# Edge and scan stage of a graph and expert kernel: one part of the distances per step, payload product set between the row products, the tiles of a slot in three places

## The diff under test

In the even step of a slot the vector engine now makes that same slot's scores (before: the next slot's, in the odd step), and the payload product moves from behind the even scan to the odd step, between the `bb` product and the `cc` product. The `bb` buffer is released ahead of the `cc` product. TensorE does the first four distances in the even step and the last three in the odd step. A slot's seven sums go in three places: tiles 0 and 1 in its odd step, 2 to 4 in the next even step, 5 and 6 in the next odd step. ScalarE's order follows. Targets and segments are loaded by their own slot, so the padding slot of `tc_d` and its store go, and so do the scores made ahead of the loop.

```diff
-    load_targets(g + 1, slot + 1)
-    load_segments(g + 1, slot + 1)
+    load_segments(g, slot)
+    load_targets(g, slot)
 # TensorE, step n
-    if n % 2:
-        sum_tiles(g, range(0, 2))
-    else:
+    late = (g - 1) % GPC if g or not first else None
+    if n % 2 == 0:
         distances(g, LEFT)
     inputs(i, n + 1)
+    if n % 2:
+        distances(g, RIGHT)
+        if late is not None:
+            sum_tiles(late, LAST)
     c.wait(hc_r)
     outputs(i, n)
-    if n % 2 == 0:
-        distances(g, RIGHT)
     add_state(n - 1)
     if n % 2:
-        sum_tiles(g, range(2, 4))
-    elif n or not first:
-        sum_tiles((g - 1) % GPC, RIGHT)
+        sum_tiles(g, FIRST)
+    elif late is not None:
+        sum_tiles(late, MIDDLE)
 # ScalarE, step n
-    if n % 2:
-        leave(t0 + g * GRP, g, range(0, 2))
-        weights((g + 1) % GPC)
-        leave(t0 + g * GRP, g, range(2, 4))
+    if n % 2 == 0:
+        masks(g, LEFT)
+        weights(g)
+        if late is not None:
+            leave(t0 + (g - 1) * GRP, late, MIDDLE)
     else:
-        masks(g, LEFT)
+        if late is not None:
+            leave(t0 + (g - 1) * GRP, late, LAST)
         masks(g, RIGHT)
-        leave(t0 + (g - 1) * GRP, (g - 1) % GPC, RIGHT)
+        leave(t0 + g * GRP, g, FIRST)
 # VectorE, step n (q = n % 2)
-    if q:
-        at = scores(i + 1 if nxt == 0 else i, nxt)
+    if q == 0:
+        at = scores(i, g)
     dbx = u * bb
     if q:
-        at = leaky(nxt, at)
+        weigh(g)
+    else:
+        at = leaky(g, at)
+    ch.after(dbx_at)
+    dve.sem_inc(bb_f, 1)
     read((n - 1) % NS, first)
-    if q:
-        exponents(nxt, at)
-    ch.after(dbx_at)
-    dve.sem_inc(bb_f, 1)
+    if q == 0:
+        exponents(g, at)
     scan
-    if q == 0:
-        weigh(g)
```

More of the change, by code:

```diff
@@ L685, in _ @@
             sp.wait_ge(tc_r, 1)
-            sp.dma_start(A["tc_d"][0:EP].rearrange("(p c) h -> p c h", p=P), tc[:, :, :]).then_inc(tw, 16)
-            sp.dma_start(A["tc_d"][EP:EP + SLOT].rearrange("(p c) h -> p c h", p=2), tc[0:2, 0:SLOT // 2, :]).then_inc(tw, 16)
+            sp.dma_start(A["tc_d"].rearrange("(p c) h -> p c h", p=P), tc[:, :, :]).then_inc(tw, 16)
             sp.wait_ge(sw, 32)
-            sp.wait_ge(tw, 32)
+            sp.wait_ge(tw, 16)
         @block.gpsimd
@@ L1079, in edges_and_scan @@
     LEFT, RIGHT = range(0, 4), range(4, GRP)
+    FIRST, MIDDLE, LAST = range(0, 2), range(2, 5), range(5, GRP)
     with ExitStack() as ctx:
@@ L1161, in _ @@
             load_chunk(0)
-            load_targets(0, 0)
-            load_segments(0, 0)
             c.turn()
@@ L1266, in sum_tiles @@
                     c.wait(pm_r)
-                    c.wait(mask_r, 2)
                 for k in tiles:
+                    if k in (LEFT[0], RIGHT[0]):
+                        c.wait(mask_r)
                     c.wait(ep_f[k % EB])
@@ L1320, in _ @@
             add_state(NS - 1)
-            sum_tiles(GPC - 1, RIGHT)
+            sum_tiles(GPC - 1, MIDDLE)
+            sum_tiles(GPC - 1, LAST)
             c.wait(yT_r)
@@ L1324, in _ @@
                 out_rows(a)
-            c.wait(seg_l[0], 16)
             c.turn()
@@ L1400, in body @@
                         prepare(i + 1, 0, last)
-                    if n % 2:
-                        leave(t0 + g * GRP, g, range(0, 2))
-                        weights((g + 1) % GPC)
-                        leave(t0 + g * GRP, g, range(2, 4))
-                    else:
-                        masks(g, LEFT)
+                    late = (g - 1) % GPC if g or not first else None
+                    if n % 2 == 0:
[3 more added lines that the diff above has]
+                            leave(t0 + (g - 1) * GRP, late, MIDDLE)
+                    else:
+                        if late is not None:
+                            leave(t0 + (g - 1) * GRP, late, LAST)
                         masks(g, RIGHT)
-                        if n or not first:
-                            leave(t0 + (g - 1) * GRP, (g - 1) % GPC, RIGHT)
+                        leave(t0 + g * GRP, g, FIRST)
                     if n in (4, 6) and not first:
@@ L1413, in _ @@
             prepare(0, 0, None)
-            weights(0)
             turn()
             chunks(act, body, turn)
-            leave(ET - GRP, GPC - 1, RIGHT)
+            leave(ET - GRP, GPC - 1, MIDDLE)
+            leave(ET - GRP, GPC - 1, LAST)
             for a in range(2):
@@ L1495, in body @@
                     q = n % 2
-                    nxt = (g + 1) % GPC
-                    if n == NS - 1:
-                        ch.after(highest)
-                    if q:
-                        at = scores(i + 1 if nxt == 0 else i, nxt)
+                    if q == 0:
+                        at = scores(i, g)
                     if n == 0:
@@ L1512, in body @@
                             dve.sem_inc(da_f, 1)
+                        ch.after(dbx_at)
+                        dve.sem_inc(bb_f, 1)
                         read((n - 1) % NS, first)
-                    if q:
-                        exponents(nxt, at)
+                    else:
+                        ch.after(dbx_at)
+                        dve.sem_inc(bb_f, 1)
+                    if q == 0:
+                        exponents(g, at)
                     if n == NS - 2:
                         ch.mark(dve.tensor_tensor(emax[:, :, :, :], emax[:, :, :, :], z[:, :, :, :], ALU.max))
-                        highest = ch.n
-                    ch.after(dbx_at)
-                    dve.sem_inc(bb_f, 1)
                     c.wait(da_r, 3 if first and n < 2 else 4)
@@ L1535, in turn @@
                 c.turn()
-            at = leaky(0, scores(0, 0))
-            exponents(0, at)
-            turn()
             chunks(dve, body, turn)
@@ L1545, in _ @@
             c.wait(da_r, 4)
-            c.wait(w_r)
             c.turn()
@@ L2515 @@
     "keys_d": ((2, NP), F32), "rank_d": ((NP,), I32), "first_d": ((ET,), I32), "v_d": ((EP, HEADS), F32),
-    "tc_d": ((EP + SLOT, 2 * HEADS), F32), "xs_d": ((NP, D), F32), "dbs_d": ((96, NP + TC), BF16),
+    "tc_d": ((EP, 2 * HEADS), F32), "xs_d": ((NP, D), F32), "dbs_d": ((96, NP + TC), BF16),
     "dtu_d": ((P, NCH + 1, 4, TC), F32), "szq_d": ((P, NCH, 4, TC), F32), "agg_d": ((EP, ROW), F32),
```

## What the kernel has to compute

```python
e = leaky_relu(s_src[src] + s_tgt[tgt], 0.2)
exp_e = exp(e - max(e))
denom = segment_sum(exp_e, tgt)
attn = exp_e / (denom[tgt] + 1e-16)
agg = segment_sum(proj[src] * attn[:, :, None], tgt)        # edges are sorted by target
...
dA = exp(dt[:, :, None] * A)                                # 256 channels x 16 states
dBx = (dt * xc)[:, :, None] * Bm[:, None, :]
h = dA_t * h + dBx_t ; y_t = h @ C_t                        # scan over the nodes
```

## Baseline

| what | value |
|---|---|
| time, median of three | 4173.88 us |
| the profiled execution, its own time | 4188.69 us |
| its span | 4186.9 us |
| VectorE busy, whole span | 2606.1 us (62%) |
| TensorE matmul busy, whole span | 2536.6 us (61%) |
| GpSimd busy, whole span | 2180.0 us (52%) |
| ScalarE busy, whole span | 1295.7 us (31%) |
| gathers of the payload, first and last start | 1105.7 and 2546.5 us |
| the weighted payload product, count and mean | 112, 2000 ns |
| the scan, count and mean | 224, 2025 ns |

### One profiled run, no edit

How to read it: one execution, slowest core, us unless ns; L and a number is a source line. 1 busy time by engine, 2 the same in 40 slices (tenths; PEclk the granted TensorE clock), 3 DMA queues, 4 the chain that set the end, 5 groups by cost and what they waited for, 6 DMA issues and landing times. The chain is left out here.

```text
span 4186.9 us, 41851 instructions
## 1 busy us (share of the span) xinstructions
PE 2536.6 (61%) x10306; PEld 1627.9 (39%) x10306; DVE 2606.1 (62%) x4222; ACT 1295.7 (31%) x3084; POOL 2180.0 (52%) x1698
## 2 busy tenths in 40 slices
PE   3332321167477777777878775276767308999822
PEld 2221100023144444444444443155545207888711
DVE  7774893388688888788787883477776400000166
ACT  1110000165455555555455552122222002222200
POOL 0003567122488878777777783666664271111264
PEclk8665555588689888888888888687777658999955
DMA  1216202333466656566565565322232326666543
GB/s 57 64 62 190 115 1 68 139 127 128 141 178 185 174 170 178 165 177 173 168 171 168 168 172 123 79 66 67 62 90 60 101 100 206 213 204 214 175 147 114
DMA packets 444975, 561.08 MB, mean 134 GB/s; under 512 B 153014, under 2 KB 383597, under 8 KB 434033
## 3 DMA queue, kind: packets, MB, share of 16 engines
q0 software_dynamic: 69840, 229.37, 19.3%
q1 hardware_dynamic: 241364, 196.07, 15.7%
q10 hardware_dynamic: 133696, 134.92, 9.8%
HBM read 328.54 MB, written 231.66 MB: 134 GB/s over the span
## 5 line engine op out<-in xcount | busy, mean ns | idle before, releaser
L1193 POOL DMA_INDIRECT run_pay<-table,run_ids x798 | 1130.7, 1417 | 288.7 <-issue 229.3
L1270 PE MATMUL run_ep<-run_pay,run_mask 128*128 128x260 f32 x1568 | 482.1, 441 | 67.6 <-ACTq L1375 64.9
L1261 PE MATMUL run_ys<-run_hc,k_ident 128*128 128x448 f32 x896 | 490.7, 683 | 1.4 <-issue 1.4
L1522 DVE TENSOR_TENSOR_SCAN run_hh<-run_da,run_dbx 128x898 f32<-128x898 f32 x224 | 453.5, 2025 | 0.1
L1270 PEld LDWEIGHTS run_ep<-run_pay,run_mask 128*128 128x128 f32 x1568 | 340.3, 223 | 273.4 <-issue 208.4
L1374 ACT ACTIVATE run_ob<-run_ep 128x260 f32<-128x260 f32 x784 | 300.6, 383 | 460.3 <-PE run_ep L1270 413.7
L2300 DVE COPY exp_xT<-exp_tr 128x512 f32<-128x512 f32 x64 | 44.3, 692 | 567.8 <-PE exp_tr L2232 564.1
L1505 DVE TENSOR_TENSOR run_dbx<-run_u,run_bb 128x896 f32<-128x896 f32 x224 | 242.9, 1085 | 243.4 <-PE run_bb L1234 238.1
L1351 ACT ACTIVATE run_da<-run_dt,run_a_neg 128x448 f32 (+1 forms) x450 | 273.2, 654 | 0.0
L1261 PEld LDWEIGHTS run_ys<-run_hc,k_ident 128*128 128x128 f32 x896 | 191.2, 225 | 146.7 <-issue 129.9
L1480 DVE TENSOR_TENSOR run_hc<-run_hh,run_cc 128x896 f32<-128x896 f32 x224 | 242.2, 1081 | 1.5 <-DVEq L83 1.5
(11 more groups left out here) (332 smaller groups left out, 4830.3 us busy)
## 6 DMA issues: line engine op xcount, KB each, us to landing
agg_d<-run_ob ACTq DMA_DIRECT2D x112, 910.0 KB, 4.8
disp_d<-ord_zero SPq DMA_DIRECT2D x16, 1024.0 KB, 29.2
exp_xt<-disp_d SPq DMA_DIRECT2D x64, 256.0 KB, 6.0
eout_d<-exp_yo ACTq DMA_DIRECT2D x64, 256.0 KB, 2.1
dtu_d<-min_dtu SPq DMA_DIRECT2D x15, 896.0 KB, 3.5
run_pay<-table,run_ids POOLq DMA_INDIRECT x798
szq_d<-min_szq SPq DMA_DIRECT2D x14, 896.0 KB, 4.4
run_szq<-szq_d SPq DMA_DIRECT2D x14, 896.0 KB, 4.8
```

Source lines behind the costliest of these rows:

```text
L1193: pool.indirect_dma_start(pay[:, g % RING, k, :], None, A["table"], bass.IndirectOffsetOnAxis(ids[:, g % GPC, k:k + 1], 0)).then_inc(gat[g ...
L1261: mm = pe.matmul(ys[:, h, 0:TC], K.ident[:, :], hc[:, n % KEPT, h, :], start=(n == 0), stop=(n == NS - 1))
L1270: pe.matmul(ep[:, k % EB, 0:ROW], mask[:, g % 2, k, :], pay[:, g % RING, k, :], start=True, stop=True).then_inc(ep_r, 1)
L1522: ch.mark(dve.tensor_tensor_scan(hh[:, q, :, :].rearrange("p a t -> p (a t)"), da[:, q, :, :].rearrange("p a t -> p (a t)"), dbx[:, q, :, ...
```

## On the chip

The edit cost 1.3% of the run time.

The changed kernel takes 4220.3 us, median of four (4215.8 to 4244.14), against 4172.39 us before; the ratio is 1.0133, with a 95% interval of 1.0097 to 1.0169. It is slower by 48 us. The profiled execution itself took 4244.14 us (before: 4188.69), its span is 4242.4 us. Both profiled executions are thus longer than the medians, by 24 and 16 us, so figures of the profile are compared with each other only.

What follows compares the result with a forecast made beforehand. VectorE (waiting for `bb`) and GpSimd share the stage's limit; afterwards GpSimd's held gathers set the pace, 20 to 155 us more over 112 slots, 50 taken: 4,224 us, range 4,105 to 4,300.

Steps and rivals of the forecast that it cites:

- That TensorE would stop holding VectorE: In this stage, most of VectorE's 238 us wait for `bb` behind TensorE should go; then GpSimd sets the pace.
- That a gather which meets a scan or the payload product is held until it ends: GpSimd gathers: one starting inside scan or payload product lasts until about 0.75 us after it ends, 2.61 and 1.68 us.
- That the distance between two long operations sets the cost: Payload product and scans: about 1.0 us apart, under the 1.25 us between free gathers, so each holds a gather.
- The sum: GpSimd stalls 4.1 to 5.4 us a slot; slot 12.9 to 14.1, not 12.7; 20 to 155 us more, 50 taken.
- The way to the other side: GpSimd's stalls stay at 3.3 us, it runs at 1,346 us, 64 us come back, 4,110 us; faster 0.33.

## Review

### Why the prediction was right

**The main cause.** The change moved the payload product from directly behind the even scan to one operation behind it, and there it holds up GpSimd's gathers; the mean gather went from 1426 to 1572 ns. 784 gathers at 146 ns more are 114 us. By the trace it is the product alone: it lengthened a gather by 0.74 us in the mean before and by 1.68 after, while the two scans together cost 2.6 us a slot in both kernels. With the product and its neighbour, the `cc` product, exchanged and nothing else changed, the mean gather is 1428 ns, that of before, and the time 4135.85 us instead of 4220.3.

**That TensorE would stop holding VectorE: right, and worth little.** The prediction had the change remove VectorE's wait for the row `bb`, after which GpSimd would set the pace. The wait, 238.1 us of a stretch of 1,410 us, is gone. But VectorE now waits 245.1 us for gathers in a stretch of the same length. The wait changed its name because GpSimd was nearly full before: only 59 us of its idle time was a full ring (43.3 us ahead of gathers and 15.6 ahead of the copies of row numbers, which the prediction left out), and this reserve is all that a faster VectorE could use while the gathers stay as long. In the changed kernel it is used up (GpSimd works or steps to its next gather in 1403.2 of 1,410 us), which gives back part of the 114 us: idle time per gather fell from 364 ns (273.8 us over 753) to 304 ns (221.1 over 727), times 784 some 47 us, and the copies with their wait take some 16 us less. The balance, some 51 us more, compares with 55.5 us between the two profiled spans and 48 us between the medians.

**That a gather which meets a scan or the payload product is held until it ends: right.** The prediction read it from single lines of the trace. Over the whole stretch it holds without exception: each of the 317 gathers over 1.1 us in the changed kernel ends 0.75 to 0.85 us after the end of such an operation, or, for 7 of them, of an addition at the end of a chunk. That the end of the operation is what lets the gather go is shown by cutting the product in two. With the product in its new place but issued as two operations the pair still takes 2.09 us, and yet the gather that starts 0.16 us into it lasts 1.74 us instead of 2.67, and the kernel takes 4092.71 us. The gathers' transfers and VectorE's bytes are the same.

The Trainium skill, "SBUF — State Buffer", section "Who interferes with whom", says that a VectorE instruction with two inputs in SBUF contends with a GpSimd instruction that reads SBUF; the section "Summary: rules for kernel authors" of the same page of the Trainium skill has the one that issues second blocked until the first finishes. The traces agree, with gathers of 2.55 to 2.67 us across operations of 2.02 us, and 0.95 us beside the `bb` and `cc` products, which have one input in PSUM. The Trainium skill, in the section "Who interferes with whom", also tells of a probe in which a tensor_tensor did not stall a DMA; here the payload product, a tensor_tensor, stalls an indirect DMA by 1.7 us, and the measurement decides for this kernel.

**That the distance between two long operations sets the cost: right, with a wrong figure in it.** The prediction set the distance, about 1.0 us, against the 1.25 us from one free gather to the next. But after the end of a long operation the held gather ends in some 0.76 us and the next one starts 0.30 us later, 1.06 us in all; and the distance is 0.90 us. The order of the two is as forecast, with 0.16 us to spare. Directly behind the first, the second long operation is more than half over after 1.06 us and holds the next gather 0.7 us; one operation later (0.90 us) it has hardly begun and holds it 1.7 us; two operations later (2.2 us) one gather has passed unhindered. Halving the product in the kernel before, where it stands back to back with the scan, left the time at 4159.95 us against 4161.18, since the gather there meets the second half as it met the second part of the whole (0.79 and 0.74 us of hold).

**The sum.** Forecast were 4.1 to 5.4 us of stalls a slot, a slot of 12.9 to 14.1 us, and 50 us more, taken from the lower part of 20 to 155 because some gathers would slip through. Measured: seven times (1572 less the free 947 ns) is 4.4 us of stalls. The product holds 1.68 us and the odd scan 1.61 (forecast 1.7 each), the even scan 1.05 (forecast 0.7 to 2.0). And the 111 intervals between the first and the last payload product are 13.21 us each (1121.2 to 2588.0 us) against 12.80 (1120.2 to 2540.9). The size was right, 4,224 forecast against 4220.3 us, but that it is within 4 us is in part luck: 50 was a choice within a range of 135 us, and its reason is not what happened. Next to none slipped through (310 gathers were held by 311 scans and products); the stalls came out low because the even scan's hold lies near the lower end of its range.

**The way to the other side** (stalls as before, a saving of 64 us) did not happen, but it was real: with the exchange the mean gather is 1428 ns, and the rest of the change is worth 28 us against the kernel before (4135.85 to 4163.92 us), less than the 64 us named. The profiled spans of the two differ by 52 us, but there the kernel before was 16 us above its median.

**What stays open.** With the product put back behind the even scan the time is 4159.68 us, not the 4105 expected from the stalls alone; there VectorE waits 137.5 us for the edge weights, scan and product are apart in two slots of three, and the product's hold is 1.10 us instead of 0.74. With the weights made earlier that wait is 37.9 us, the hold 0.90 us, the mean gather 1443 ns and the time 4142.16 us, still above the 4095 to 4130 us expected. The longer hold (0.16 us on 105 of 776 gathers, some 22 ns in the mean) is enough for the 17 ns by which that mean gather exceeds the 1426 of the kernel before. The expected times were reckoned with 13.2 us a slot, a figure of the changed kernel's profiled execution, but taken off its median time, which is 24 us shorter; moved up by 24 us the range would hold 4142.16 us. That this is the whole of the gap was not tested.

### What to carry to other kernels

When GpSimd makes gathers all the time, look at the longest of its instructions and at what VectorE runs in the same microseconds: where the length follows VectorE's operation, the order of VectorE's list sets the speed of the gathers. In these runs it paid to put operations that hold them back to back, or to cut one that stands alone into pieces, and to leave the free ones together so that whole gathers pass between. And before a wait is removed, add up how much idle time the next engine has left: 59 us of waits for a free ring slot, not the 238 us of the wait that was removed, was the most that this stretch could give back with gathers as long as they were.

### What was not expected of the hardware

A small copy on GpSimd is held in the same way as a gather. With the product after the `cc` product, a copy of 28 indices, 0.2 us elsewhere, began 0.92 us into the odd scan and ended with it:

```profile
1885.81 2.02 DVE L1525 TENSOR_TENSOR_SCAN run_hh<-run_da,run_dbx 128x898 f32<-128x898 f32 x1
1886.73 1.11 POOL L1208 COPY run_ids<-run_idx 128x28 int32 x1
1888.11 0.97 POOL L1191 DMA_INDIRECT run_pay<-table,run_ids  x1 [0.27 <-POOL run_ids L1208]
```

Two half products cost VectorE almost nothing over one whole (2.09 against 2.02 us), so a cut in the right place took some 120 us off the changed kernel without any work removed.
